# A bias moved from a GpSimd addition in the second aggregation to a third matmul in the first

## The diff under test

The rows of the second table get b2 in layer 1: between the two matmuls with W2x a third one of a row of ones (1 x 128) with the row b2 (1 x 256) is added into the same accumulation. In layer 2 the addition on GpSimd and its semaphore are gone, and VectorE waits for the load of x itself.

```diff
@@ phase_aggregate: buffers
             aggT = [T(f"aggT{q}", [P, KF, P]) for q in range(2)]
+            ones_row = T("ones_row", [1, P])
@@ gpsimd
-            def residual(g, b, k):
-                if layer == 2:
-                    pool.wait_ge(own_loaded[b], own_count(g, k))
-                    nc.gpsimd.tensor_tensor(res[b][:], res[b][:], v["b2_row"][:].unsqueeze(1).broadcast_to([P, GROUP, D]),
-                                            ALU.add).then_inc(xb_ready, 1)
-
-            ring(pool, NG, gather, residual, SLOTS)
+            ring(pool, NG, gather, lambda g, b, k: None, SLOTS)
@@ vector
+            if layer == 1:
+                nc.vector.memset(ones_row[:], 1.0)
...
                     if layer == 2:
-                        dve.wait_ge(xb_ready, g + 1)
+                        dve.wait_ge(own_loaded[b], own_count(g, k))
@@ tensor
-                    for c in range(KF):
+                    nc.tensor.matmul(outp[:, 0:OC], aggT[q][:, 0, :], v["W2x"][:, 0, :], start=True, stop=False)
+                    nc.tensor.matmul(outp[:, 0:D], ones_row[:], v["b2_row"][0:1, :], start=False, stop=False, skip_group_check=True)
+                    for c in range(1, KF):
                         ins = nc.tensor.matmul(outp[:, 0:OC], aggT[q][:, c, :], v["W2x"][:, c, :],
-                                               start=(c == 0), stop=(c == KF - 1))
+                                               start=False, stop=(c == KF - 1))
```

More of the change, by code:

```diff
@@ L701, in phase_aggregate @@
             aggp_ready, aggT_ready, outp_ready, out_taken = (S(n) for n in ("aggp_ready", "aggT_ready", "outp_ready", "out_taken"))
-        else:
-            xb_ready = S("xb_ready")
         pool_chain, bad_ready = S("pool_chain"), S("bad_ready")
```

## What the kernel has to compute

```python
def gat_conv(x, src, dst, W, a_s, a_d, b, heads, ch):
    h = (x @ W).reshape(-1, heads, ch)
    e = leaky_relu(al_s[src] + al_d[dst], 0.2)        # al_s, al_d: h times a_s, a_d
    alpha = ...                                       # softmax of e over the edges of one dst
    out = segment_sum(alpha[:, :, None] * h[src], dst, num_segments=20000)
    return out.reshape(-1, heads * ch) + b

h1 = relu(gat_conv(layernorm(x), src, dst, W1, ..., b1, 4, 64))
x  = x + gat_conv(h1, src, dst, W2, ..., b2, 1, 256)  # 10000 edges and a loop at each of 20000 nodes
x  = x + experts(layernorm(x))                        # 8 experts, dense, fp32
```

## Where the time went without the edit

| what | value |
|---|---|
| time, median of 3 | 4037.3 us |
| profiled execution, span | 4041.6 us |
| busy in the span | PE 91%, DVE 63%, ACT 53%, POOL 15% |
| 505 to 780 us (layer 1): busy, granted clock, DMA share | PE 216.44, DVE 194.69, ACT 102.34, POOL 94.82 of 275 us; 0.92; 0.50 |
| 950 to 1140 us (layer 2): the same | PE 130.77, DVE 167.30, ACT 11.50, POOL 127.36 of 190 us; 0.59; 0.64 |
| the same stretches, DMA | 148 and 198 GB/s |

### One profiled run, no edit

How to read it: one execution, slowest core, us unless ns; L and a number is a source line. 1 busy time by engine, 2 the same in 40 slices (tenths; PEclk the granted TensorE clock), 3 DMA queues, 4 the chain that set the end, 5 groups by cost and what they waited for, 6 DMA issues and landing times.

```text
span 4041.6 us, 60272 instructions
## 1 busy us (share of the span) xinstructions
PE 3690.1 (91%) x20743; PEld 3168.8 (78%) x20743; DVE 2547.7 (63%) x6038; ACT 2153.9 (53%) x3545; POOL 603.5 (15%) x552
## 2 busy tenths in 40 slices
PE   7768888666759999999999999999999999999999
PEld 5657666555647888888888888888888888888888
DVE  6547777588885656565565655656555565656564
ACT  3433444100005666666666666666666666666666
POOL 3444333466630000000000000000000000000000
PEclk9989999655568999999999999999999999999999
DMA  7554554466640000000000000000000000000000
GB/s 195 173 171 127 146 153 135 137 198 205 185 148 16 11 12 22 12 22 11 22 12 11 22 12 22 11 12 22 11 22 12 22 11 12 22 11 22 12 8 11
DMA packets 195509, 242.21 MB, mean 60 GB/s; under 512 B 55916, under 2 KB 164930, under 8 KB 195274
## 3 DMA queue, kind: packets, MB, share of 16 engines
q1 hardware_dynamic: 144154, 167.28, 13.3%
q0 software_dynamic: 21120, 64.41, 5.0%
q10 hardware_dynamic: 30000, 7.07, 0.9%
HBM read 154.42 MB, written 84.29 MB: 59 GB/s over the span
## 4 chain that ended last, share of the span: by engine, by line
PE 68%; issue 1%; ACT 1%; DVE 0%; DMA 0%; POOL 0%; ACTq 0%; DVEq 0%
PE e_u L1256 43%; PE e_y L1284 22%; PE e_misc L1235 1%; PE e_misc L1229 1%; PE e_misc L1222 1%; PE e_misc L1247 0%; PE e_misc L1241 0%; ACT e_h L1113 0%; ACT e_h_hi L1113 0%; DMA e_xin<-x_table 0%; DVE e_h_lo L1188 0%; DVE e_stats L1138 0%; DVE e_z L1148 0%; DVE e_z_lo L1154 0%; ACT e_z_hi L1100 0%
## 5 line engine op out<-in xcount | busy, mean ns | idle before, releaser
L1188 DVE TENSOR_TENSOR e_h_lo<-e_h,e_h_hi 128x512 fp32r<-128x512 f32 (+1 forms) x1280 | 873.3, 682 | 1095.6 <-ACT e_h_hi L1113 1095.6
L1113 ACT ACTIVATE e_h<-e_u,bn_shift,bn_scale 128x512 f32<-128x512 f32 (+1 forms) x1280 | 986.6, 771 | 815.8 <-PE e_u L1256 815.8
L1113 ACT ACTIVATE e_h_hi<-e_u,bn_shift,bn_scale 128x512 fp32r<-128x512 f32 (+1 forms) x1280 | 975.2, 762 | 0.0
L1284 PE MATMUL e_y<-Wo_hi,e_h_hi 128*128 128x256 f32 x2512 | 702.6, 280 | 2.2 <-DVE e_h_lo L1188 2.2
L1284 PE MATMUL e_y<-Wo_lo,e_h_hi 128*128 128x256 f32 x2512 | 700.9, 279 | 0.0
L1284 PE MATMUL e_y<-Wo_hi,e_h_lo 128*128 128x256 f32 x2512 | 700.6, 279 | 0.0
L1256 PE MATMUL e_u<-e_h_hi,fW_hi 128*128 128x512 f32 (+1 forms) x1280 | 512.1, 400 | 32.8 <-issue 27.6
L1207 DVE SCALAR_TENSOR_TENSOR e_acc<-e_y,e_share,e_acc 128x256 f32<-128x256 f32 x1256 | 519.8, 476 | 2.4 <-PE e_y L1284 2.4
L1256 PE MATMUL e_u<-e_h_hi,fW_lo 128*128 128x512 f32 (+1 forms) x1280 | 500.8, 391 | 0.0
L1256 PE MATMUL e_u<-e_h_lo,fW_hi 128*128 128x512 f32 (+1 forms) x1280 | 500.0, 391 | 0.0
L1256 PE MATMUL e_u<-e_z_hi,fW_lo 128*128 128x512 f32 (+1 forms) x1280 | 500.0, 391 | 0.0
(11 more groups left out here) (163 smaller groups left out, 4466.8 us busy)
## 6 DMA issues: line engine op xcount, KB each, us to landing
h_table<-hrow POOLq DMA_DIRECT2D x40, 528.0 KB, 3.7
g_own<-h_table SPq DMA_DIRECT2D x20, 1056.0 KB, 10.1
h_table<-g_res SPq DMA_DIRECT2D x20, 1032.0 KB, 7.0
g_own<-h_table SPq DMA_DIRECT2D x20, 1032.0 KB, 9.9
x_table<-g_res SPq DMA_DIRECT2D x20, 1024.0 KB, 5.5
xin<-in_x SPq DMA_DIRECT2D x39, 512.0 KB, 3.8
e_xin<-x_table SPq DMA_DIRECT2D x39, 512.0 KB, 3.6
out<-e_acc SPq DMA_DIRECT2D x39, 512.0 KB, 2.8
```

Of the source, the lines that this page charges most:

```text
L1113: ins = nc.scalar.activation(o[:, c, 0:last_w], up[l][:, c, 0:last_w], ACT.Relu, bias=shift[l][:, e, c:c + 1], scale=scale[l][:, e, c:c + 1])
L1188: nc.vector.tensor_tensor(h_lo[l][:, c, 0:w], h[l][:, c, 0:w], h_hi[l][:, c, 0:w].bitcast(F32), ALU.subtract).then_inc(lo_ready[l], 1)
L1284: ins = nc.tensor.matmul(yp[:, j, :], hh[:, c, j * P:(j + 1) * P], ww[:, e, c, :], start=(n == 0), stop=(n == len(terms) - 1))
```

## Timing with the edit

The edit cost 0.73% of the run time.

The time went from 4042.4 us to 4071.0 us (medians of runs side by side); the ratio is 1.0073, with a 95% interval of 1.0049 to 1.0098. The kernel became slower by 0.7%. The profiled execution after has a span of 4076.5 us, 34.9 us over that of before.

What follows compares the result with a forecast made beforehand. The prediction took VectorE to bound the second aggregation and TensorE to be near its limit in the first. A gain of 80 us and a loss of 55 us made -25 us, so 4,012 us, range 3,978 to 4,046.

Steps and rivals of the forecast that it cites:

- VectorE sets the pace of the second aggregation and loses GpSimd's whole addition: Second aggregation: VectorE, busy 167.30 of 190 us, loses 4.5 of 21.4 us per group, 90 us over 20 groups.
- TensorE at a low clock and the DMA would take back 10 of 90 us: Second aggregation: TensorE at clock 0.59 and DMA rising to about 250 GB/s fill some of the gap; gain 80 us.
- the price of the third matmul: First aggregation: two more records at 0.265 us in each of 160 tiles, 85 us at most and nearer 80.
- a third of the matmul would be absorbed by waits: First aggregation: TensorE's idle waits, about 2.6 us of a group's 22.1, absorb a third of the cost; loss 55 us.
- The way to the other side: Second aggregation: TensorE or loads of x become the limit, gain only 35 us; first aggregation pays 85 us; about 4,087 us.

## Afterwards

### Why the prediction was wrong

**The outcome and its cause.** The kernel became 0.7% slower (ratio 1.0073) because the third matmul, a stationary of one row between two of 128 rows, cost the first aggregation 129.4 us (423.0 to 552.4 us from its first to its last output), more than the 84.7 us that the second aggregation gained. What made it dear was the single row, not the third matmul: with the same matmul given 128 rows the first aggregation took 445.9 us and the kernel 3976.0 us, 1.6% under the kernel before; with the third matmul left out it took 423.9 us and the kernel 3954.4 us. Of the 129.4 us, about 23 are the price of a third matmul of 128 rows, and 106.5 that of its shape.

**What the shape costs.** Two things, read from the traces. First, at the one-row matmul and at the full one behind it no weight load ran ahead of the matmul in front: the loads began after a gap of 0.33 us, and the output of a tile took 1.69 us at full clock where it took 1.30 us with 128 rows, 0.39 x 160 = 62 us. With 32 rows the steps were the same as with one; with 96 rows the loads ran ahead again and the first aggregation took 449.7 us. The Trainium skill ("TensorEngine Tiling (Array Packing)", Tiling Modes, Key Properties) has that TensorE drains when the tiling mode changes, and its modes have 32, 64 or 128 rows. The trace fits that, with bare loads at 1 and 32 rows and none at 96 (64 wasn't tried), if a plain matmul sets the mode that its rows need; that it does is an inference from these runs, which the page doesn't state.

Second, TensorE's clock fell. Over the whole first aggregation its mean was 0.90 with one row, 0.93 with 32 rows and 0.99 to 1.00 with 96 and 128. TensorE ran the same 2,394 matmul records each time, and they kept it busy for 529.9 us with one row, 510.2 with 32 and 415.3 with 128. So one row cost 114.6 us of busy time (8 us came back as less idle time): 62 are the bare loads, and 52 are left. As an estimate, if all of this work went by the clock, the clock withheld would be worth 0.10 x 552.4 = 55 us. With 32 rows 33 us are left against 0.07 x 533.4 = 37 us, and with one row on 8 of the 256 columns, at 0.96, 17 us (after 13 for the longer steps) against 0.04 x 474.5 = 19 us. In all three what is left follows the clock and stays just under the estimate. No run changed the clock alone, so its share is an estimate and not a measurement; that few rows bring both costs, and 96 or 128 rows neither, is measured.

**Point by point.**
- That VectorE sets the pace of the second aggregation and loses GpSimd's whole addition of 4.5 us per group, 90 us in all, held: with the same 804 instructions VectorE was busy there for 89.3 us less. The gain was forecast as 80 us and is 84.7 us (82.7 us with the third matmul left out). An operation on 8x127 values fell from a mean of 2,694 ns to 279 ns. The Trainium skill ("SBUF — State Buffer", Who interferes with whom) has it that a VectorE instruction with two SBUF inputs contends with a GpSimd instruction that reads SBUF, and that the order of issue decides which of the two is blocked. The trace agrees on the first, with 5.14 us for that operation, which reads both inputs from SBUF, beside an addition of 4.50 us; it doesn't show the second, since the held operation is recorded as starting 0.48 us before the addition.
- That TensorE at a low clock and the DMA would take back 10 of 90 us held in part: VectorE's idle time rose by 4.6 us, while the DMA went from 198 to 245 GB/s (950 to 1,140 us). Which of the two caused it, if either did, is not shown.
- The step that failed is the price of the third matmul: two records at 0.265 us in each of 160 tiles, "85 us at most and nearer 80, since its weights are one row", of which 55 would remain. The price was taken from matmuls whose neighbours have the same 128 rows. The single row was counted as a small saving and was the main expense, so "at most" was no bound: the first aggregation lost 129.4 us.
- That a third of the matmul would be absorbed by waits was too little for the matmul that was priced. With 128 rows the steps from matmul to matmul say 0.43 x 160 = 69 us, and only 22 us showed up in the first aggregation (445.9 against 423.9 us with the third matmul left out); TensorE's idle time before the transposes, waiting for VectorE, fell from 27.5 to 11.9 us in 300 us, and the granted clock there was 1.00 against 0.98 before the change. Had the matmul been of 128 rows, the forecast of 4,012 us would have erred the other way, by 36 us.
- The way to the other side that was named (a new limit in the second aggregation that leaves 35 us of gain, 4,087 us) lies close to the 4,071 us measured, but by luck: the gain was whole, and the loss was half as much again as the 85 us that this way allowed for.

### What to carry to other kernels

Before a small matmul goes into a chain of full ones, look at the number of its rows, not only at its columns: a bias by a stationary of one row cost 129 us over 160 tiles here, and the same bias by 96 or 128 equal rows that sum to one cost 23 to 27 us. In a trace the sign is a weight load with an idle gap before it that no engine ended, beside a granted clock that falls while TensorE is busy. It is a sign and no proof: before the loads of a tile's first matmul with W2x such gaps stood with 128 rows too (19.7 us in 300), so compare the load with the same one in a kernel of equal rows. And an addition on a GpSimd that has time to spare can cost VectorE nearly its whole length (4.2 of 4.5 us a group here): read the mean of VectorE's two-input operations against the same operation where GpSimd is quiet.

### What the runs showed that was not expected

- A one-row matmul of 8 columns was dearer than a full one of 256: 1.38 against 1.30 us for the output of a tile, and 474.5 against 445.9 us for the first aggregation.
- The granted clock fell while the profile shows TensorE as not idle. In the changed kernel, in stretches of 2 us (busy us of PE, PEld, DVE, ACT and POOL, then the clock):

```profile
488.00:490.00 2.00, 2.00 (x9) 1.02 (x8) 2.00 (x2) 0.77 (x3) 0.00 (x0) 1.00 0.00 0
490.00:492.00 2.00, 2.00 (x19) 1.97 (x18) 1.84 (x9) 0.39 (x1) 0.00 (x0) 1.00 0.00 0
492.00:494.00 2.00, 2.00 (x10) 1.28 (x9) 1.84 (x8) 0.62 (x2) 0.29 (x2) 0.93 0.00 0
494.00:496.00 2.00, 2.00 (x8) 1.71 (x8) 1.71 (x6) 0.39 (x1) 1.70 (x2) 0.50 0.18 46
```

  It goes from 1.00 (2.4 GHz) to 0.50 (1.2 GHz) at 2.00 us of 2.00 busy, so the busy time of TensorE doesn't tell where the clock falls. The two records of the second full matmul of a tile took 1.23 us as it fell (from 493.71 us) and 0.70 us at full clock (from 487.12 us). With 128 rows and a like share busy (279.88 of 300 us) the mean was 1.00. Why few rows bring it down was not tried.
- The second aggregation ran at a granted clock of 0.67 in 950 to 1,140 us after the change, up from 0.59 in the same stretch, with the same work on TensorE packed into less time.
